# GpSimd in VectorE's place for the adds of layer 3's transposed halves, in a four-layer graph network kernel

## What was changed

The eight adds move from VectorE's queue to GpSimd's. Chunks 0 to 5 stand ahead of GpSimd's wait for the stage's last adjacency product, chunk 6 right behind the first two row loads, and chunk 7 behind the waits for the stores of x and ahead of the first shift transfer. Tiles, operands and semaphores stay the same.

```diff
+            def add_halves(c):
+
+                if c == 0:
+                    pool.wait_ge(group_done, staged(3) + 2 * GROUPS)
+                if c == NC - 2:
+                    pool.wait_ge(group_done, staged(4))
+                from_ = own_of(c)
+                if c < NC - 1:
+                    pool.wait_ge(own_in, (2 * NC + c + 1) * 16)
+                else:
+                    pool.wait_ge(own_end_in, 16)
+                nc.gpsimd.tensor_tensor(T_of(c).rearrange("p k (t n) -> p t k n", t=TPC), from_[:, :, 0, :, :],
+                                        from_[:, :, 1, :, :], ALU.add).then_inc(own_added, 1)
...
+            for c in range(NC - 2):
+                add_halves(c)
             pool.wait_ge(group_done, staged(4))
             for h in range(2):
                 load_row(TPC, h)
+            add_halves(NC - 2)
 
             pool.wait_ge(row_used, 8)
             nc.gpsimd.memset(Yb[:, 5 * TPC:NT, :, F:YW], 1.0).then_inc(ones_set, 1)
...
             for s in range(2):
                 pool.wait_ge(x_out[s], 16 * 3 * H)
+            add_halves(NC - 1)
             store_shifts(0)
...
-            def add_halves(c):
...
                 for c in range(NC if l > 0 else 0):
-                    if l == 3 and 0 < c < NC - 1:
-                        add_halves(c - 1)
                     post(c, c % 2, c // 2, ch)
...
             dve.wait_ge(group_done, staged(4))
-            add_halves(NC - 2)
             dve.wait_ge(t_in, 32)
             dve.wait_ge(t_copied, 2)
             for t in range(TPC):
-                if t == 2:
-                    add_halves(NC - 1)
                 dve.wait_ge(row0_in[2 * t + 1], 16)
```

More of the change, by code:

```diff
@@ L1613, in att_chunk @@
                                             ALU.add if s == 0 else ALU.subtract).then_inc(lin_ready, 1)
-            dve.wait_ge(group_done, staged(4))
-            add_halves(NC - 2)
             dve.wait_ge(t_in, 32)
```

## The computation

```python
h = relu(layernorm(x)); x = x + leaky_relu(norm(adj + I) @ (h @ W) + bias)          # 0
h = relu(layernorm(x)); x = x + L1(h, adj, W1, W2)                                   # 1
h = relu(layernorm(x)); x = x + relu(norm(adj + I) @ h @ W.T + b)                    # 2
h = relu(layernorm(x))                                                               # 3
e = leaky_relu(Wh1 + Wh2.T, 0.2); mask = adj > 0        # Wh1, Wh2: h @ W @ halves of a
p = softmax(where(mask, e, -1e12)); n = -softmax(where(mask, -e, -1e12))
x = x + elu(concat([p @ h, n @ h], axis=1) @ wtrans)
```

## Baseline

| what | value |
| --- | --- |
| median of three runs | 2058.19 us |
| the profiled execution's own time, and its span | 2057.26 us, 2055.5 us |
| TensorE busy | 2014.0 us (98%) |
| VectorE busy | 1328.7 us (65%) |
| ScalarE busy | 991.7 us (48%) |
| GpSimd busy | 105.5 us (5%) |
| VectorE's eight adds (line 1330) | 1.22 us each; six from 918.4 to 1078.4 us, one at 1119.9, one at 1132.0 |
| transposition of chunk 6, issue to landing | 9.5 us |
| transposition of chunk 7, issue to landing | 6.4 us |

### Its profile

One profiled execution on the slowest core, in us unless ns is written; L12 is line 12 of the kernel. 1 busy time (PEld: TensorE's weight loads), 2 busy tenths in 40 slices (PEclk: granted clock), 3 DMA queues, 4 the chain that ended last, 5 costly groups with the idle time before them and its releaser, 6 DMA issues.

```text
span 2055.5 us, 25452 instructions
## 1 busy us (share of the span) xinstructions
PE 2014.0 (98%) x10232; PEld 1459.2 (71%) x10232; DVE 1328.7 (65%) x2051; ACT 991.7 (48%) x1295; POOL 105.5 (5%) x175
## 2 busy tenths in 40 slices
PE   4999999999999999999999999999999999999999
PEld 3888875555545555545544688888888888888887
DVE  7855440000043232435487999999999999999665
ACT  6856350000020001000012779787888888787964
POOL 0011340000000000000000000000000000000000
PEclk9999999999999999999999999999999999999999
DMA  9998352010321213311367647363645455362400
GB/s 379 390 349 302 112 184 75 21 41 21 103 52 42 82 41 98 130 47 38 87 142 237 162 160 239 115 214 129 206 147 173 171 153 211 106 238 82 113 14 18
DMA packets 118374, 289.03 MB, mean 141 GB/s; under 512 B 62128, under 2 KB 69040, under 8 KB 101616
## 3 DMA queue, kind: packets, MB, share of 16 engines
q1 hardware_dynamic: 102880, 213.18, 32.1%
q0 software_dynamic: 10528, 66.36, 10.5%
q10 hardware_dynamic: 4848, 7.87, 1.1%
HBM read 245.89 MB, written 28.90 MB: 134 GB/s over the span
## 4 chain that ended last, share of the span: by engine, by line
PE 96%; DVE 3%; DMA 1%; ACT 0%; issue 0%; SPq 0%; POOL 0%; DVEq 0%; ACTq 0%
PE ps L1899 43%; PE ps L1825 32%; PE ps L1677 11%; PE ps L1840 7%; PE ps L1797 2%; DMA big<-in_adj_t 1%; PE ps L1755 1%; DVE stat L1218 0%; DVE acc L1172 0%; DVE feat L1230 0%; DVE work L1372 0%; DVE stat L1381 0%; DVE work L1378 0%; DVE x_mv L1219 0%; ACT big L756 0%
## 5 line engine op out<-in xcount | busy, mean ns | idle before, releaser
L1825 PE MATMUL ps<-big,feat 128*128 128x512 fp8e4 x3072 | 669.3, 380 | 4.2 <-DVE feat L1301 4.2
L1825 PEld LDWEIGHTS ps<-big,feat 128*128 128x128 f16 x3072 | 301.1, 98 | 366.2 <-DVE feat L1301 5.2
L1899 PE MATMUL ps<-big 128*128 128x257 f32 x2048 | 449.0, 380 | 0.0
L1899 PE MATMUL ps<-big,work 128*128 128x257 f32 x2048 | 449.0, 380 | 0.0
L1899 PEld LDWEIGHTS ps<-big,work 128*128 128x128 f32 x2048 | 388.5, 190 | 55.8 <-issue 0.5
L1899 PEld LDWEIGHTS ps<-big 128*128 128x128 f32 x2048 | 388.4, 190 | 55.4
L1677 PE MATMUL ps<-feat,big 128*128 128x256 f16 x2048 | 224.7, 273 | 0.0
L1677 PEld LDWEIGHTS ps<-feat,big 128*128 128x128 fp8e4 x2048 | 199.9, 98 | 23.4
L756 ACT ACTIVATE big<-big 128x2048 bf16<-128x2048 f32 (+1 forms) x124 | 182.3, 1487 | 15.8 <-DMA big<-in_adj_t 15.7
L1007 ACT ACTIVATE big<-feat,uv_sb 128x512 f32<-128x512 f32 x256 | 163.2, 708 | 30.9 <-PE ps L1899 30.9
L1007 ACT ACTIVATE work<-feat,uv_sb 128x512 f32<-128x512 f32 x256 | 163.4, 712 | 20.8 <-PE ps L1899 20.7
(11 more groups left out here) (172 smaller groups left out, 1320.1 us busy)
## 6 DMA issues: line engine op xcount, KB each, us to landing
big<-in_adj_t SPq DMA_DIRECT2D x64, 1024.0 KB, 7.1
feat<-in_adj POOLq DMA_DIRECT2D x56, 1024.0 KB, 5.2
big<-in_adj_t SPq DMA_DIRECT2D x80, 512.0 KB, 10.2
work<-in_adj_t SPq DMA_DIRECT2D x27, 512.0 KB, 7.5
x_spill<-work SPq DMA_DIRECT2D x24, 512.0 KB, 3.0
feat<-h_spill SPq DMA_DIRECT2D x23, 512.0 KB, 3.6
feat<-in_adj_t SPq DMA_DIRECT2D x21, 512.0 KB, 9.3
work<-x_spill SPq DMA_DIRECT2D x16, 512.0 KB, 4.2
```

The source lines that it names most:

```text
L1825: ins = mm(ps[:, bank + f, :], parts[:, j, h, f * P:(f + 1) * P], adj_units[:, c, j, :], start=(fresh and h == 0), stop=(end and h == 1), ...
L1899: return mm(ps[:, 4 * s + t, 0:YW], quads[k % RING][:, jj, t * P:(t + 1) * P], Yb[:, y_at(j), s, :], start=(j == 0), stop=(j == NT - 1), s ...
```

## On the chip

New time over old: 1.0019, so close to no change.

The changed kernel takes 2062.15 us in the median of 16 runs (2061.0 to 2066.88), the kernel before 2058.36 us in the median of 16 (2055.76 to 2062.41). The medians are 3.8 us apart. The ratio is 1.0019, with a 95% interval of 1.0012 to 1.0026: slower, clear of the noise of this comparison, and just inside 0.2%.

The account below looks back on a forecast made before the run. TensorE was taken to bound the kernel, waiting for another engine only once from 880 us on, for 3.1 us. The moves summed to 0, plus 0.3 us for interference: 2058.5 us, range 2055.0 to 2062.3.

Parts of the forecast that it names:

- the term for interference between VectorE and GpSimd: Added on top of a sum of 0 gained and 0 lost: 0.3 us for a little interference.
- within 0.2% as held likeliest: Whole kernel: a time within 0.2% of the kernel before, chance 0.87.
- placed the add at 1109 to 1112 us: Chunk 6: GpSimd adds at about 1109 to 1112, ahead of VectorE's 1119.9; nothing on TensorE waits for it.
- strongest way to the other side: VectorE stands still while GpSimd adds, delaying the last post and the searches: 3.6 us together, a time of 2061.8 us.
- anything slower than 0.2%: Whole kernel: slower by over 0.2%, chance 0.08.
- searches that overrun their slack: In the slower case, searches lose 2.9 less 1.2 us, overrunning the 1.0 us of slack by 0.7.
- the adds of chunks 0 to 5 are worth nothing: Chunks 0 to 5 fall in a stretch without a TensorE wait, so moving their adds is worth 0.
- taking VectorE's own adds of chunks 6 and 7 away shortens nothing: Chunk 6's add came behind the chain TensorE waits on; chunk 7's removal only enlarges slack of 1.0 us: 0.
- The estimate for GpSimd's add: Each add on GpSimd, four times the columns of one taking 0.73 us: 2.6 to 2.9 us, about 22 us in all.

## Afterwards

### Why the range held and where the sum missed

- The time, 2062.15 us, fell inside the forecast range of 2055.0 to 2062.3 us by 0.15 us, and within 0.2% as held likeliest, but it is 3.65 us above the point of 2058.5 us. The failed step is the term for interference between VectorE and GpSimd: 0.3 us was put down without a row behind it, and the stretch from TensorE's first spread of row values to the attention's first product, the transition, grew from 63.1 to 66.4 us. That the range held is in part luck: its upper end was set by a case whose items came out otherwise (below).
- The main cause of the longer time: GpSimd's add of chunk 6 runs at 1110.16 to 1112.27 us, across VectorE's last post, which TensorE's only wait behind 880 us hangs on. One VectorE instruction of 0.42 us took 2.10 us, and TensorE's wait grew from 3.07 to 4.74 us. With all eight adds on GpSimd and this one held until the post was over, the transition was 63.1 us, as before the change; with this add alone on GpSimd it was 66.5 us, as with the whole change (66.4).
- The prediction saw the pieces: it placed the add at 1109 to 1112 us, knew that the last post led to TensorE's wait, and named the stall as its strongest way to the other side, at 3.6 us in all. It held that case to be unlikely, with 0.08 for anything slower than 0.2%. In the traces this stall came each time a search or an elementwise instruction with two inputs in SBUF, the on-chip memory, met an add of GpSimd's.
- Its sum for that case, 3.6 us, came near the measured 3.4 by luck, from other items. It took up to 2.9 us for the stall and 0.7 us for searches that overrun their slack. Measured were 1.67 us for the stall, nothing for the searches, and 1.70 us for the clock, which it did not have. Chunk 7's add did stretch one search from 2.29 to 4.08 us, but the shifts were ready at 1149.73 us and TensorE's spread came 24.47 us after the one before it, as it did before the change.
- The clock's part: in the kernel before the granted clock stayed at its upper level (2.4 GHz) behind the wait of 3.07 us. Behind the wait of 4.74 us it was at the lower one (1.2 GHz) for part of 1116.8 to 1120.8 us, and 16 products took 8.80 in place of 7.10 us. It comes from the length of the wait and not from GpSimd: with VectorE's post made 1.7 us longer and GpSimd idle, the same 4.74 and 8.80 us appeared; with five unused products run in the wait of the changed kernel, the products behind it took 7.10 us and the transition 64.7 us.
- Two steps held: that the adds of chunks 0 to 5 are worth nothing, though two of them stretched a search of VectorE's from 2.29 to 3.97 us, and that taking VectorE's own adds of chunks 6 and 7 away shortens nothing. With chunk 6's add held until the post was over, all eight adds on GpSimd left the transition at 63.1 us.
- The estimate for GpSimd's add, 2.6 to 2.9 us from four times a shorter one, was too long: 2.11 us was measured. If the two lengths, 0.73 us for 256 columns and 2.11 us for 1024, lie on one line, about 0.27 us of each does not grow with the columns; this is an estimate, as the two differ in the type of their inputs. An estimate by the Trainium skill, GPSIMD Engine Reference, section 3.1, from its 2.6 cycles for each element at 1.2 GHz, is 2.2 us for 1024 elements; the trace is close to it.
- How the two engines met is seen in the trace: whichever of the two started later was held until the other had ended, and then took its usual length or up to 0.2 us less. The stretched instruction of 0.42 us ended 0.28 us after the add, the stretched search of 2.29 us ended 2.15 us after it, and chunk 7's add of 2.11 us ended 1.98 us after the search that it met. The Trainium skill, SBUF — State Buffer, section "Who interferes with whom", says that VectorE and GpSimd share a port pair, that the one that issues first has it for its whole instruction, and that the other "fully blocks". By that rule a VectorE instruction with two SBUF inputs, or a tensor_scalar in a two-port mode, is held behind a GpSimd add, and one that reads a PSUM operand and one from SBUF is not. The trace agrees: line 1384 of the changed kernel, with two inputs in SBUF, took 2.10 us, and line 1378, with one input in PSUM, stayed at 0.48, though it met the add for only 0.17 us. In the run with one add on GpSimd a tensor_scalar of three columns took 2.05 us; its mode is not seen in the trace.
- Of the 3.8 us between the medians the transition explains 3.4. The rest is below what these runs can tell: two executions of the unchanged kernel were 3.7 us apart before they even came there. The total times of other kernels with the longer transition do not show the 3.4 us in full. With chunk 6's add alone on GpSimd the median was 0.2 us over that of the kernel before (interval to 2.9 us), and with the longer post 1.0 us over it (to 3.1 us). So the cost and its cause are shown for the transition; what else moves the total stays open.

### What to carry to other kernels

Before work goes from VectorE to an idle GpSimd, lay its new time over VectorE's timeline: where it falls on a chain that TensorE waits for, charge the full length of the add, up to 2.1 us here, to that chain, and hold the add back by one semaphore until the chain is through. When a wait of TensorE's grows, add the clock behind it as a term of its own: here 1.7 us more of waiting cost 3.4 us. Where the total time varies by as much as the effect, compare the length of one stretch between two fixed instructions in the traces; it repeated within 0.1 us (63.1 us in four traces, 66.4 to 66.5 in three), while the totals of the kernel before spread over 9 us. Here the move was worth nothing even with the add held back, since TensorE did not wait for any of the adds.

### What the runs showed of the hardware that was not expected

- A VectorE instruction of three columns, 0.17 us, was held for nearly the whole of a GpSimd add of 2.11 us and took 2.05 us. The length of this stall was set by the add and not by the instruction that met it.
- The hold works both ways: GpSimd's add started during a search of 2.29 us was recorded as 3.16 us, and as 3.50 us in the run with chunk 6's add held, against 2.11 us alone.
- TensorE's products behind a wait of 3.07 us ran at 2.4 GHz in three traces (two of the kernel before, one with chunk 6 held), and behind waits of 4.74, 4.87 and 4.74 us at 1.2 GHz for about 3.4 us (worked out from the granted clocks of the windows, such as 0.87 and 0.70 over 4 us each), each time with about 1.7 us lost.
